# Layer norms of a decoder layer on VectorE: two-tile forms (broadcast reciprocal deviation, filled constant) in place of tensor-scalar forms

## The chip, the cores and the metric

The kernel runs on all 8 cores of one Trainium2 chip. Each core works on its own 16 of the 128 sequences; the cores exchange nothing. The metric is the device time in microseconds (us) of the slowest core. Engines are called by the names of the profile: PE (TensorE, with PEld for its weight loads), DVE (VectorE), ACT (ScalarE), POOL (GpSimd), SP (SyncE, which issues the DMAs).

## The reference

One pre-norm decoder layer in float32 on x of 128 sequences x 128 tokens x 256 features:

```python
def _layernorm(x, axis=-1, eps=1e-05):
    m = jnp.mean(x, axis=axis, keepdims=True)
    v = jnp.var(x, axis=axis, keepdims=True)
    return (x - m) / jnp.sqrt(v + eps)
...
    x = x + _L0_attn_ref(_layernorm(x, axis=-1), ...)             # causal, 16 heads, latent keys and values
    x = x + _L0_xattn_ref(_layernorm(x, axis=-1), ctx, ctx, ...)  # 16 heads, biases
    x = x + _L0_ffn_ref(_layernorm(x, axis=-1), ...)              # router top 2 of 8 experts, one shared
```

So each token is normalised three times over its 256 features. Inside the self attention a fourth, smaller norm runs over the 64 latent features.

## The kernel before

A core takes its 16 sequences as 8 blocks of 2 (`NSEQ`). A tile of activations is 128 partitions (tokens) x 2 sequences x 256 features in float32. For each block three norms are computed, called by their use: `self` (SELF_IN, source `x_in`), `cross` (CROSS_IN, source `x1`), `ffn` (FFN, source `x2`, in the trace `x_halves`); the last block's third norm is called `last` (LAST_FFN). That makes 24 norms a core.

One norm is a chain over two engines. On DVE, step "moments" (`measure`): two `bn_stats` (L1000), a tiny memset, two `bn_aggr` (L1005), and one instruction that adds EPS to the two variances of a token (L1008). On POOL, step "rstd": one `pow` with the exponents in `minus_half` (L767). Back on DVE, step "normalise": for each of the two sequences one instruction (L1016) that subtracts the mean and multiplies by the reciprocal deviation, both given as one value per partition. Then PE transposes the result (L1273) and ACT and DVE split it in two float16 halves (L839, L1021).

Blocks are software-pipelined. Each engine works through an order of steps that is written out by hand (the strings of `ORDER`, one letter per step, one string per engine), so steps of up to three blocks alternate on an engine and never overtake one another. Engines are coupled by semaphores alone: every producer counts up, every consumer waits for a count. The weights are loaded, scaled and split in two float16 halves (L828 on ACT, L978 on DVE) during the first 80 us.

Other lines that the prediction names: L797 and L805 are POOL's work on the rotary embedding (two inputs in SBUF, 128x512), L814 scales an expert's hidden values on POOL (`hidden_c`), L786 masks the causal probabilities on POOL (one input in SBUF), L1163 is DVE's row maximum of scores, L1130 forms the low halves of cross-attention queries and keys on DVE from a PSUM bank, a per-partition bias and a float16 tile, L1149 adds the value bias on DVE, L1110 normalises the latent, L1173 and L1176 split the row maxima, L1036 to L1061 are the router's arithmetic.

POOL begins the program by filling constants, the last of which raises the semaphore `constants_filled`; two selects behind them raise `constants_built`, for which PE waits before its first instruction.

Of the kernel before, what the change touches and what calls it, by code (L numbers as in the profile page):

```python
# [7 lines left out]
F32 = mybir.dt.float32  # L8
F16 = mybir.dt.float16
BF16 = mybir.dt.bfloat16  # L10
ALU = mybir.AluOpType
# [7 lines left out]
P = 128  # L19
BATCH, SEQ, D = 128, 128, 256  # L20
# [5 lines left out]
NSEQ = 2  # L26
# [20 lines left out]
EPS = 1e-5  # L47
# [8 lines left out]
SELF_IN, SELF_OUT, CONTEXT, CROSS_IN, CROSS_OUT, FFN, LAST_FFN, WEIGHTS, PADDING, WARM = range(10)  # L56
# [262 lines left out]
def decoder_layer(nc, x, ctxT, wide, expert_down, latent_weights, constants, rotary_table, out):  # L319
    ctx_stack = ExitStack()  # L320
    with ctx_stack:
        def sb(name, shape, dt):
            return ctx_stack.enter_context(nc.sbuf_tensor(name, shape, dt))
# [4 lines left out]
        def sem(name):  # L328
            return ctx_stack.enter_context(nc.semaphore(name))
# [24 lines left out]
        causal_bf = sb("causal_bf", [P, SEQ], BF16)  # L354
        earlier = sb("earlier", [P, EXPERTS, EXPERTS], F32)
        minus_half = sb("minus_half", [P, NSEQ], F32)


        NORMED = (SELF_IN, CROSS_IN, FFN, LAST_FFN)
# [2 lines left out]
        moments = {z: sb(f"moments_{tag[z]}", [P, NSEQ, 2], F32) for z in NORMED}  # L362
        variance = {z: sb(f"variance_{tag[z]}", [P, NSEQ], F32) for z in NORMED}
        rstd = {z: sb(f"rstd_{tag[z]}", [P, NSEQ], F32) for z in NORMED}
        x_in = sb("x_in", [P, NSEQ, D], F32)
        normed = {z: sb(f"normed_{tag[z]}", [P, NSEQ, D], F32) for z in (CROSS_IN, FFN)}
# [142 lines left out]
        constants_filled = sem("constants_filled")  # L509
# [64 lines left out]
        def ffn_block(z, b):  # L574

            return 0 if z == LAST_FFN else b
# [29 lines left out]
        def setup_of(z, b):  # L606
            return down_bank if (z, b) in EARLY_SETUP else setup_bank
# [4 lines left out]
        def _(sp):  # L612
# [47 lines left out]
            def load_chunk(n):  # L660

                if n >= STAGED:
                    sp.wait_ge(chunk_lo, n - 1)
                src, _, _ = chunk(n)
                tile, _ = staged(n)
                sp.dma_start(staging[tile][:, 0:src.shape[1]], src).then_inc(chunk_loaded[tile], 16)
# [74 lines left out]
        def _(pool):  # L741
            nc.gpsimd.memset(ident[:, :], 0.0)
            nc.gpsimd.memset(earlier[:, :, :], 1.0)
            for s in range(NSEQ):
                nc.gpsimd.memset(top_parts[s][:, :].bitcast(F32), 0.0)
            nc.gpsimd.memset(units[:, :].bitcast(F32), TOP_UNIT_TWICE)
            nc.gpsimd.memset(minus_half[:, :], -0.5).then_inc(constants_filled, 1)
            pool.wait_ge(constants_filled, 1)
            nc.gpsimd.affine_select(out=ident[:, :], in_=ident[:, :], compare_op=ALU.not_equal, fill=1.0,
# [11 lines left out]
            for z, kind, n, b in steps_of(POOL):  # L761
# [19 lines left out]
                if kind == "mask":  # L781
                    s, g = divmod(n, GROUPS)
# [191 lines left out]
        def _(dve):  # L974
# [6 lines left out]
            def hold(k):  # L981

                nc.vector.memset(wait_holder[:, k:k + 1], 0.0)

            def norm_source(b, z):
                return {SELF_IN: x_in, CROSS_IN: x1[b % 2], FFN: x2[b % 2], LAST_FFN: x2[b % 2]}[z]

            def measure(b, z):

                src = norm_source(b, z)  # L990
                if z == SELF_IN:
                    dve.wait_ge(x_loaded.sem, x_loaded.at(b))
                if z == CROSS_IN:
                    for s in range(NSEQ):
                        dve.wait_ge(residual_added[SELF_OUT][s].sem, residual_added[SELF_OUT][s].at(b))
                if z in FFNS:
                    for s in range(NSEQ):
                        dve.wait_ge(residual_added[CROSS_OUT][s].sem, residual_added[CROSS_OUT][s].at(b))
                for s in range(NSEQ):
                    last = nc.vector.bn_stats(stats[z][:, s, :], src[:, s, :])  # L1000
                last.then_inc(norm_steps[z].sem, 1)
                dve.wait_ge(norm_steps[z].sem, norm_steps[z].at(ffn_block(z, b), 1))
                hold(2 * NSEQ + NORMED.index(z))
                for s in range(NSEQ):
                    last = nc.vector.bn_aggr(moments[z][:, s, :], stats[z][:, s, :])  # L1005
                last.then_inc(norm_steps[z].sem, 1)
                dve.wait_ge(norm_steps[z].sem, norm_steps[z].at(ffn_block(z, b), 2))
                nc.vector.tensor_scalar(variance[z][:, :], moments[z][:, :, 1], EPS, None,  # L1008
                                        ALU.add).then_inc(norm_steps[z].sem, 1)

            def normalise(b, z):

                src = norm_source(b, z)
                dve.wait_ge(rstd_done[z].sem, rstd_done[z].at(ffn_block(z, b)))
                for s in range(NSEQ):
                    last = nc.vector.tensor_scalar(normed[z][:, s, :], src[:, s, :], moments[z][:, s, 0:1],  # L1016
                                                   rstd[z][:, s:s + 1], ALU.subtract, ALU.mult)
                last.then_inc(norm_done[z].sem, 1)

            def remainder(lo, src, hi):  # L1020
# [43 lines left out]
            for z, kind, n, b in steps_of(VECTOR):  # L1064
# [4 lines left out]
                if kind == "moments":  # L1069
                    measure(b, z)  # L1070
                if kind == "normalise":
                    normalise(b, z)
# [17 lines left out]
                if kind == "latent_moments":  # L1090

                    dve.wait_ge(latent_projected.sem, latent_projected.at(b))
                    for s in range(NSEQ):
                        last = nc.vector.bn_stats(lat_stats[:, s, :], setup_of(z, b)[:, s * LATENT:(s + 1) * LATENT])
# [3 lines left out]
                    for s in range(NSEQ):  # L1098
                        last = nc.vector.bn_aggr(lat_moments[:, s, :], lat_stats[:, s, :])
# [5 lines left out]
                if kind == "latent_normalise":  # L1105

                    dve.wait_ge(latent_rstd.sem, latent_rstd.at(b))
                    for s in range(NSEQ):
                        for k in range(2):
                            last = nc.vector.tensor_scalar(  # L1110
                                lat_twice[:, s, k, :], setup_of(z, b)[:, s * LATENT:(s + 1) * LATENT],
                                lat_moments[:, s, 0:1], lat_rstd[:, s:s + 1], ALU.subtract, ALU.mult)
# [7 lines left out]
                if kind in ("keys_lo", "queries_lo"):  # L1120
# [8 lines left out]
                    for m in range(KT):  # L1129
                        last = nc.vector.scalar_tensor_tensor(  # L1130
                            out=cross_qk_lo[:, m0 + m, :], in0=setup_of(z, b)[:, m * T:(m + 1) * T],
                            scalar=bias[:, m:m + 1], in1=cross_qk_hi[:, m0 + m, :],
                            op0=ALU.add, op1=ALU.subtract)
                    last.then_inc(done.sem, 1)
                if kind == "values_add":
# [12 lines left out]
                    for s in range(NSEQ):  # L1148
                        last = nc.vector.scalar_tensor_tensor(  # L1149
                            out=values[CROSS_OUT][h][:, s, :, 0:HD],  # L1150
                            in0=setup_of(z, b)[:, s * D:(s + 1) * D].rearrange("p (h d) -> p h d", h=HEADS),
                            scalar=1.0 / WS, in1=b3_sb[:, :].rearrange("p (h d) -> p h d", h=HEADS),
                            op0=ALU.mult, op1=ALU.add)
                    last.then_inc(values_ready[CROSS_OUT].sem, 1)

                if kind == "top":

                    s, g = divmod(n, GROUPS)
# [8 lines left out]
                if kind == "top_split":  # L1167
                    pb = phased(z, b)
                    if pb == 0:
# [7 lines left out]
                                                   op0=ALU.mult, op1=ALU.subtract).then_inc(top_steps[z][n].sem, 1)  # L1177
# [20 lines left out]
                if kind == "residual":  # L1198
# [3 lines left out]
                    if z == SELF_OUT:  # L1202
# [4 lines left out]
                        dst, src = x1[h], x_again  # L1207
                    else:
# [7 lines left out]
                        dst, src = x2[h], x1[h]  # L1216
                    nc.vector.scalar_tensor_tensor(
                        out=dst[:, n, :], in0=out_bank[n][:, D:2 * D], scalar=1.0 / WS, in1=src[:, n, :],
                        op0=ALU.mult, op1=ALU.add).then_inc(residual_added[z][n].sem, 1)
# [5 lines left out]
                if kind == "product":  # L1225

                    dve.wait_ge(f.tanh_done.sem, f.tanh_done.at(fb, n + 1))
                    if f.hidden_done.begun(fb, n):
                        dve.wait_ge(f.hidden_done.sem, f.hidden_done.at(fb, n))
                    nc.vector.scalar_tensor_tensor(out=f.gated[:, :], in0=f.tanh_sb[:, :], scalar=1.0,  # L1230
                                                   in1=f.gate_up_bank[n % 2][:, 0:T], op0=ALU.add,
                                                   op1=ALU.mult).then_inc(f.gated_done.sem, 1)
# [4 lines left out]
                    elif f.hidden_scaled.begun(fb, n - SHARED_TILES - 1):  # L1237
# [3 lines left out]
                                                   in1=f.gated[:, :], op0=ALU.mult,  # L1241
                                                   op1=ALU.mult).then_inc(f.hidden_done.sem, 1)
                if kind == "result":

                    dve.wait_ge(f.down_done.sem, f.down_done.at(fb))
                    if f.result_stored.begun(fb - 1):
                        dve.wait_ge(f.result_stored.sem, f.result_stored.at(fb - 1))
                    nc.vector.scalar_tensor_tensor(
                        out=f.result[:, :, :].rearrange("p s d -> p (s d)"), in0=f.down_bank[:, :],
                        scalar=1.0 / (WS * WS), in1=x2[b % 2][:, :, :].rearrange("p s d -> p (s d)"),  # L1250
                        op0=ALU.mult, op1=ALU.add).then_inc(f.result_done.sem, 1)
# [354 lines left out]
```

## Time and profile before

| | |
|---|---|
| time, median of 3 runs | 475.01 us (474.12 to 475.08) |
| the profiled execution's own time | 475.62 us |
| its span on the slowest core (core 1) | 473.9 us; the 8 cores 467.3 to 473.9 us |
| DVE busy on that core | 355.8 us (75%), 979 instructions |
| PE busy | 415.1 us (88%); weight loads 346.0 us (73%) |
| ACT, POOL busy | 252.7 us (53%), 231.1 us (49%) |
| chain that ended last, by engine | PE 37%, DVE 33%, issue 8%, POOL 8%, ACT 7%, DMA 3% |

The span is the time from the first to the last instruction of the core; 475.62 less 473.9, some 1.7 us, lies around it. "Busy" counts the durations of an engine's instructions. The chain is followed back from the last instruction, at each step to what released it or to the instruction before it on its engine; only what lies on it sets the end.

### The profile page before, as it was taken

The page shows a single profiled execution, that of the slowest core. Times are in us where ns is not written, and L with a number is a line of the kernel's source. Part 1 is how long each engine was busy: PE and PEld are TensorE (multiplying, and loading weights), DVE is VectorE, ACT ScalarE, POOL GpSimd, SP SyncE. Part 2 cuts the span into 40 slices and gives each one's busy share as a digit, 9 for nine tenths or more (in the row PEclk, how much of TensorE's full clock was granted, in tenths as well). Part 3 has the DMA queues.
Part 4 walks back from the last instruction along what each step waited for, and adds up shares of the span by engine and source line. Part 5 has one row for each costly group of instructions (what it writes and reads, how often), then busy time and mean ns, then how long its engine had stood idle before and what let it go on. Part 6 is the DMA issues. An engine that isn't in the chain of part 4 may idle for free.

```text
span 473.9 us, 12745 instructions; the slowest of 8 cores (467.3 to 473.9 us)
## 1 busy us (share of the span) xinstructions
PE 415.1 (88%) x4902; PEld 346.0 (73%) x4902; DVE 355.8 (75%) x979; ACT 252.7 (53%) x569; POOL 231.1 (49%) x308
## 2 busy tenths in 40 slices
PE   6666778877999989999999998997999998769995
PEld 6565567765878777887788777885878787657884
DVE  3678899999767889888997787687668776477443
ACT  3436456652577457746755476547563643533332
POOL 3667566230674563655366433843274324412764
PEclk9899989998999999999999999999999999998999
DMA  7666355311412120423142105310420051002201
GB/s 204 160 164 174 103 129 129 94 41 26 152 49 55 35 71 28 136 68 84 52 140 75 46 3 155 82 37 24 124 57 4 24 127 32 3 24 90 89 3 46
DMA packets 43849, 37.20 MB, mean 79 GB/s; under 512 B 5644, under 2 KB 40844, under 8 KB 42764
## 3 DMA queue, kind: packets, MB, share of 16 engines
q1 hardware_dynamic: 43788, 36.38, 28.0%
q8 instruction: 39, 0.64, 0.6%
q14 instruction: 22, 0.18, 0.1%
HBM read 21.38 MB, written 2.16 MB: 50 GB/s over the span
## 4 chain that ended last, share of the span: by engine, by line
PE 37%; DVE 33%; issue 8%; POOL 8%; ACT 7%; DMA 3%; SPq 1%; POOLq 0%; DVEq 0%; ACTq 0%
PE gate_up_bank L1264 11%; PE down_bank L1264 7%; DVE top_score L1163 5%; PE score_bank L1441 5%; PE setup_bank L1264 4%; DVE gated L1230 2%; POOL hidden_c L814 2%; POOL hidden_lo L819 2%; PE out_bank L1470 2%; DVE top_prompt L1163 2%; PE out_bank L1264 2%; DVE wide_lo L978 2%; DVE cross_qk_lo L1130 2%; DVE hidden L1240 2%; DVE lat_twice L1110 2%
## 5 line engine op out<-in xcount | busy, mean ns | idle before, releaser
L819 POOL TENSOR_TENSOR hidden_lo<-hidden_c,hidden_hi 128x256 f16<-128x256 f32 x70 | 47.0, 671 | 78.1 <-ACT hidden_hi L971 78.1
L1163 DVE TENSOR_REDUCE top_score<-score_bank 128x4 f32<-128x512 f32 x102 | 68.2, 685 | 13.9 <-PE score_bank L1441 13.4
L1264 PE MATMUL gate_up_bank<-xT_hi_ffn,wide_hi 128*128 128x256 f16 x280 | 77.6, 277 | 0.0
L1264 PE MATMUL gate_up_bank<-xT_hi_ffn,wide_lo 128*128 128x256 f16 x280 | 77.3, 276 | 0.0
L1264 PE MATMUL gate_up_bank<-xT_lo_ffn,wide_hi 128*128 128x256 f16 x280 | 77.3, 276 | 0.0
L936 ACT ACTIVATE probs<-score_bank 128x512 f32<-128x512 f32 x102 | 59.9, 599 | 19.0 <-PE score_bank L1441 18.1
L814 POOL TENSOR_TENSOR hidden_c<-hidden,coef_rows 128x256 f32<-128x256 f32 x56 | 40.8, 728 | 53.9 <-DVE hidden L1240 43.8
L971 ACT CAST hidden_hi<-hidden_c 128x256 f16<-128x256 f32 x70 | 28.4, 406 | 55.4 <-POOL hidden_c L814 52.7
L1230 DVE SCALAR_TENSOR_TENSOR gated<-tanh_sb,gate_up_bank 128x256 f32<-128x256 f32 x70 | 29.2, 417 | 31.2 <-ACT tanh_sb L957 30.4
L786 POOL TENSOR_SCALAR_AFFINE_SELECT probs<-probs 128x512 f32<-128x512 f32 x64 | 42.1, 671 | 16.3 <-ACT probs L936 16.1
L957 ACT ACTIVATE tanh_sb<-gate_up_bank 128x256 f32<-128x256 f32 x70 | 26.9, 384 | 22.9 <-PE gate_up_bank L1264 22.7
L1264 PE MATMUL down_bank<-down_hi,hidden_hi 128*128 128x256 f16 x112 | 30.8, 275 | 5.7 <-POOL hidden_lo L819 5.4
L797 POOL TENSOR_TENSOR rotary_parts<-rotary_parts 128x512 f32<-128x512 f32 x16 | 21.4, 1340 | 28.1 <-DVE rotary_parts L1086 28.1
L917 ACT CAST score_bank<-causal_bf 128x512 f32<-128x512 bf16 x48 | 28.3, 594 | 9.0 <-DVE top_score L1163 8.9
L1264 PE MATMUL down_bank<-down_hi,hidden_lo 128*128 128x256 f16 x112 | 30.5, 272 | 0.0
L1264 PE MATMUL down_bank<-down_lo,hidden_hi 128*128 128x256 f16 x112 | 30.5, 272 | 0.0
L1264 PEld LDWEIGHTS gate_up_bank<-xT_hi_ffn,wide_hi 128*128 128x128 f16 x280 | 27.7, 99 | 3.8 <-issue 1.0
L1264 PEld LDWEIGHTS gate_up_bank<-xT_hi_ffn,wide_lo 128*128 128x128 f16 x280 | 27.7, 99 | 3.7
L1264 PEld LDWEIGHTS gate_up_bank<-xT_lo_ffn,wide_hi 128*128 128x128 f16 x280 | 27.8, 99 | 2.9
L1441 PE MATMUL score_bank<-k_packed_selfo,q_packed_selfo 96*128 96x128 f16 x256 | 25.3, 222 | 2.8 <-ACT score_bank L917 1.9
L1240 DVE SCALAR_TENSOR_TENSOR hidden<-gate_up_bank,gated 128x256 f32<-128x256 f32 x56 | 23.8, 424 | 1.9
L1441 PE MATMUL score_bank<-k_packed_crosso,q_packed_crosso 96*128 96x128 f16 x248 | 23.0, 224 | 2.1 <-DVE top_score L1163 1.1
(289 smaller groups left out, 1214.4 us busy)
## 6 DMA issues: line engine op xcount, KB each, us to landing
coef_rows<-coef_scratch_ffn SPq DMA_DIRECT2D x7, 1024.0 KB, 6.7
x_in<-in_x SPq DMA_DIRECT2D x8, 256.0 KB, 4.1
ctxT_in<-in_ctxT SPq DMA_DIRECT2D x16, 128.0 KB, 2.6
x_again<-in_x SPq DMA_DIRECT2D x8, 256.0 KB, 4.6
q_packed_selfo<-self_qk_hi SPq DMA_DIRECT2D x64, 32.0 KB
k_packed_selfo<-self_qk_hi SPq DMA_DIRECT2D x32, 64.0 KB, 2.5
k_packed_crosso<-cross_qk_hi SPq DMA_DIRECT2D x32, 64.0 KB, 4.4
q_packed_crosso<-cross_qk_hi SPq DMA_DIRECT2D x32, 64.0 KB, 2.4
```

What stands on the lines that cost most here:

```text
L786: nc.gpsimd.affine_select(out=weights, in_=weights, compare_op=ALU.is_ge, fill=0.0, base=0, pattern=[[0, HG], [1, SEQ]], channel_multiplie ...
L814: nc.gpsimd.tensor_tensor(f.hidden_c[:, n % 2, :], f.hidden[:, n % 2, :], f.coef_rows[:, e, :], ALU.mult).then_inc(f.hidden_scaled.sem, 1)
L819: nc.gpsimd.tensor_tensor(f.hidden_lo[:, n % 2, :], f.hidden_c[:, n % 2, :], f.hidden_hi[:, n % 2, :], ALU.subtract).then_inc(f.hidden_lo_ ...
L917: nc.scalar.copy(banks[g % len(banks)][:, :].rearrange("p (h k) -> p h k", h=HG), causal_bf[:, :].unsqueeze(1).to_broadcast([P, HG, SEQ])) ...
L936: nc.scalar.activation(probs[s][:, g * HG:(g + 1) * HG, :], bank[:, :].rearrange("p (h q) -> p h q", h=HG), ACT.Exp, scale=SCORE_SCALE).th ...
L957: nc.scalar.activation(f.tanh_sb[:, :], f.gate_up_bank[n % 2][:, 0:T], ACT.Tanh, scale=0.5 / WS).then_inc(f.tanh_done.sem, 1)
L971: nc.scalar.copy(f.hidden_hi[:, n % 2, :], f.hidden_c[:, n % 2, :]).then_inc(f.hidden_hi_done.sem, 1)
L1163: nc.vector.reduce_max((top_prompt if b in PROMPT[z] else top_score)[s][:, heads:heads + HG], bank[:, :].rearrange("p (h k) -> p h k", h=H ...
L1230: nc.vector.scalar_tensor_tensor(out=f.gated[:, :], in0=f.tanh_sb[:, :], scalar=1.0, in1=f.gate_up_bank[n % 2][:, 0:T], op0=ALU.add, op1=A ...
L1240: nc.vector.scalar_tensor_tensor(out=dst, in0=f.gate_up_bank[n % 2][:, T:2 * T], scalar=0.5 / WS, in1=f.gated[:, :], op0=ALU.mult, op1=ALU ...
L1264: last = mm(dst, a, b, start=(n == 1 and not opened), stop=(closes and n == 3 * len(pairs)), skip_group_check=True)
L1441: last = mm(bank[:, k * SEQ:(k + 1) * SEQ], q, keys, start=(k == 0 and not masks), stop=not shifts, skip_group_check=True)
```

## The change

Both DVE instructions of a norm that take a tile and per-partition or constant scalars become forms that take two tiles. L1008 adds a tile `eps` (128x2, filled once by POOL) with `tensor_tensor`. L1016 becomes `scalar_tensor_tensor`: the mean stays a per-partition scalar, the reciprocal deviation becomes a second tile read with a broadcast along the 256 features. The first `measure` waits for `constants_filled`, since `eps` is filled by then. POOL has one more memset ahead of `constants_filled`. The latent's norm (L1103, L1110) stays as it is.

```diff
+        eps = sb("eps", [P, NSEQ], F32)
...
             nc.gpsimd.memset(units[:, :].bitcast(F32), TOP_UNIT_TWICE)
+            nc.gpsimd.memset(eps[:, :], EPS)
             nc.gpsimd.memset(minus_half[:, :], -0.5).then_inc(constants_filled, 1)
...
                 dve.wait_ge(norm_steps[z].sem, norm_steps[z].at(ffn_block(z, b), 2))
-                nc.vector.tensor_scalar(variance[z][:, :], moments[z][:, :, 1], EPS, None,
+                if z == SELF_IN and b == 0:
+                    dve.wait_ge(constants_filled, 1)
+                nc.vector.tensor_tensor(variance[z][:, :], moments[z][:, :, 1], eps[:, :],
                                         ALU.add).then_inc(norm_steps[z].sem, 1)
...
                 for s in range(NSEQ):
-                    last = nc.vector.tensor_scalar(normed[z][:, s, :], src[:, s, :], moments[z][:, s, 0:1],
-                                                   rstd[z][:, s:s + 1], ALU.subtract, ALU.mult)
+                    last = nc.vector.scalar_tensor_tensor(out=normed[z][:, s, :], in0=src[:, s, :],
+                                                          scalar=moments[z][:, s, 0:1],
+                                                          in1=rstd[z][:, s:s + 1].to_broadcast([P, D]),
+                                                          op0=ALU.subtract, op1=ALU.mult)
                 last.then_inc(norm_done[z].sem, 1)
```

## Rows read from the trace of the kernel before

**Rows 1.** The page: busy time by engine, and the chain by engine.

```profile
PE 415.1 (88%) x4902; PEld 346.0 (73%) x4902; DVE 355.8 (75%) x979; ACT 252.7 (53%) x569; POOL 231.1 (49%) x308
PE 37%; DVE 33%; issue 8%; POOL 8%; ACT 7%; DMA 3%; SPq 1%; POOLq 0%; DVEq 0%; ACTq 0%
```

**Rows 2.** Instructions of L1016 and L1008: duration ns min/median/max, first and last start.

```profile
L1016 DVE TENSOR_SCALAR x_in<-x_in,moments_self,rstd_self x16: 403/407/821, 6.4 to 247.4; 128x256 f32<-128x256 f32 x16
L1016 DVE TENSOR_SCALAR normed_cross<-x,moments_cross,rstd_cross x16: 403/409/1356, 61.2 to 383.7; 128x256 f32<-128x256 f32 x16
...
L1008 DVE TENSOR_SCALAR variance_self<-moments_self x8: 169/170/995, 5.4 to 241.7; 128x2 f32<-128x2 f32 x8
```

**Rows 3.** Groups of DVE instructions by form: busy us, mean ns of one, idle before.

```profile
L1130 DVE SCALAR_TENSOR_TENSOR cross_qk_lo<-setup_bank,b_scaled,cross_qk_hi 128x256 f16<-128x256 f32 x26 | 11.3, 476 | 0.9 <-ACT cross_qk_hi L895 0.9
L1110 DVE TENSOR_SCALAR lat_twice<-setup_bank,lat_moments,lat_rstd 128x64 f32<-128x64 f32 x32 | 8.8, 336 | 1.2 <-POOL lat_rstd L791 1.1
L1149 DVE SCALAR_TENSOR_TENSOR values_crosso<-setup_bank,constants_sb 128x256 f32<-128x256 f32 x12 | 4.5, 418 | 1.0 <-PE setup_bank L1264 1.0
L1094 DVE BATCH_NORM_STATS2 lat_stats<-setup_bank 128x6 f32<-128x64 f32 x16 | 2.8, 218 | 0.4 <-PE setup_bank L1264 0.2
L1045 DVE TENSOR_TENSOR greater_ffn<-logits_ffn 128x64 bf16<-128x64 f32 x14 | 3.1, 221 | 0.2
L1061 DVE SCALAR_TENSOR_TENSOR coef_ffn<-rank_ffn,router_probs_ffn 128x16 f32<-128x16 f32 x7 | 1.2, 176 | 0.2
L1039 DVE TENSOR_TENSOR shifted_logits_ffn<-logits_ffn,top_logit_ffn 128x16 f32<-128x16 f32 x7 | 1.2, 175 | 0.2
```

**Rows 4.** The chain, in order of time: start us, us, what.

```profile
2.27 6.14 DMA x_halves<-in_latent_weights
...
61.31 1.60 DVE normed_cross L1016 x2
77.77 0.95 DVE variance_self L1008
...
107.23 0.87 DVE cross_qk_lo L1130 x2
...
147.32 0.74 DVE normed_cross L1016 x2
...
167.64 0.76 DVE values_crosso L1149 x2
...
171.59 0.36 DVE variance_ffn L1008
...
173.10 0.84 DVE normed_ffn L1016
...
206.44 1.14 DVE x_in L1016 x2
...
223.86 0.45 DVE variance_ffn L1008
...
416.78 0.75 DVE normed_ffn L1016 x2
```

**Rows 5.** Timeline of core 1 at 206 us: start us, us, engine, line, operation.

```profile
206.44 1.14 DVE L1016 TENSOR_SCALAR x_in<-x_in,moments_self,rstd_self 128x256 f32<-128x256 f32 x2
206.61 0.82 POOL L814 TENSOR_TENSOR hidden_c<-hidden,coef_rows 128x256 f32<-128x256 f32 x1 [0.64 <-DVE hidden L1240]
```

**Rows 6.** Timeline of core 7 at 432 us.

```profile
431.91 0.73 POOL L814 TENSOR_TENSOR hidden_c<-hidden,coef_rows 128x256 f32<-128x256 f32 x1 [1.99 <-issue]
...
432.39 0.27 DVE L1039 TENSOR_TENSOR shifted_logits_last<-logits_last,top_logit_last 128x16 f32<-128x16 f32 x1
```

**Rows 7.** L1176, two inputs in SBUF: duration ns min/median/max.

```profile
L1176 DVE SCALAR_TENSOR_TENSOR top_parts<-top_score,top_parts x26: 174/174/605, 108.8 to 407.2; 128x16 f16<-128x16 f32 x26
```

**Rows 8.** Timeline of the start: POOL, then DVE.

```profile
1.24 0.10 POOL L747 MEMSET minus_half<- 128x2 f32 x1
...
5.38 0.17 DVE L1008 TENSOR_SCALAR variance_self<-moments_self 128x2 f32<-128x2 f32 x1
```

## The prediction

> **What bounds the kernel now.** I read the page's busy times and its chain first, then the spans of the cores, then the two changed lines with their minimum, median and maximum, then DVE's groups by form, then the chain in order of time, and at last the timeline of DVE and POOL around every long instance of the changed lines. No engine is full: PE is busy 88% of the span, DVE 75%, and the chain that ended last runs 37% of its length over PE and 33% over DVE [rows 1]. So this is a web of four engines in fixed orders, and DVE time counts where it lies on the chain. The chain in order of time shows where that is. It passes through L1016 in 10 of the 24 norms of core 1; the first and the last of them, at 61.31 and 416.78 us, and two between are in [rows 4]. It passes through L1008 eleven times.
>
> The changed lines have a floor and a tail [rows 2]. L1016 takes 403 to 409 ns from minimum to median, but up to 1356; L1008 takes 170 ns, but up to 995, for two elements. The tail is a wait inside the instruction. At 206.44 us two instances of L1016 take 1.14 us together instead of 0.74 [rows 4, 5]: POOL's `hidden_c` was issued at 206.61 while the first ran, held back to 0.82 us, then the second DVE instruction ended 0.15 us after it (206.44 + 1.14 = 207.58 against 206.61 + 0.82 = 207.43). One of the two always waits for the other. On core 1 four pairs of L1016 (excess 0.36 to 0.94 us, 2.1 us in all) and four instances of L1008 (2.0 us in all) are hit.
>
> **L1016, no contention (20 pairs).** Removed is a 128x256 instruction of 403 to 409 ns that has one tile input and two per-partition scalars. It is cheap for its length: L1110, the same form from PSUM, needs 336 ns for 64 elements [rows 3], so 192 elements more cost only some 70 ns. The new form is a two-tile instruction of 256 elements with one per-partition scalar. L1130 is exactly that, with PSUM in place of one SBUF input: 476 ns [rows 3]. L1149, the same two-tile form with a constant scalar, takes 418, so the per-partition scalar costs 58 ns; the latent's two cost about 118 (336 against the 218 ns of `bn_stats` over the same 64 elements). What counts is the pair: 0.74 us for two L1016, 0.87 us for two L1130, 0.76 us for two L1149 [rows 4]. I take L1130's, +0.13 us a pair. The ends: +0.02 (the scalar is free here, L1149) and +0.67 (below, half pace).
>
> The Trainium skill ("VectorE: DVE Perf Modes", section on the perf-mode tier table) says that fp32 `tensor_scalar` from SBUF to SBUF runs at twice the pace of a two-tile instruction, since the latter has no port left for a second element. The low price per element in L1016 agrees. By that factor of two alone an instruction would gain 128 x 0.96 = 123 ns, a pair 0.25 us and the chain 2.5 us, an estimate from the page; the pair rows, in which one of two per-partition scalars goes away too, give 0.13 us and 1.3 us.
>
> **L1016 under contention (4 pairs on core 1).** In [rows 5] the second instruction ends 0.15 us behind POOL's. In the new form POOL gets its turn when a longer first instruction ends, 476 - 404 = 72 ns later, and the second has its longer run still to do: about 0.13 us more behind POOL's end. So +0.20 us instead of +0.13, and POOL's own instruction +0.07. Three of the four (61.31, 173.10, 206.44 us) are on the chain [rows 4].
>
> **Does the contention stay?** The new form has two SBUF inputs. L1176, a two-tile instruction with both inputs in SBUF, takes 174 ns and once 605 [rows 7], while POOL scaled `hidden_c`. L1039, whose second input is a broadcast along the innermost dimension as the new one's is, takes 175 ns [rows 3], but 274 ns on core 7, where it began at 432.39 with POOL's L814 running from 431.91 to 432.64: it ended at 432.66 [rows 6]. So both the two-tile form and the broadcast wait for POOL. I keep all the waits. The skill's page "SBUF — State Buffer", section "Who interferes with whom", states the same lock for an instruction with two SBUF inputs against a GpSimd one that reads SBUF, and for the two-port form against any; memsets apart, every POOL instruction here reads SBUF.
>
> **L1008 (24 instances).** 170 ns before [rows 2]; the nearest two-tile ones are L1039's 175 ns for 16 elements and L1061's 176 [rows 3], less 14 elements at the 0.96 ns that L1045 against L1039 gives ((221 - 175) / 48): 162 ns. Between -8 and +5 ns an instance, eleven on the chain: 0.0 to -0.1 us. I take 0; its waits for POOL stay by the same argument.
>
> **Start.** One more memset of 0.10 us on POOL, ahead of the two selects that PE waits for; PE then only warms up, and the chain's beginning is the load of the latent weights, 2.27 to 8.41 us [rows 4]. The first L1008 is at 5.38 us and `constants_filled` at 1.34 [rows 8], so the added wait is met 4 us earlier. Nothing. Without that cover it would be 0.1 us. No DMA and no queue is moved.
>
> **Sum.** DVE gets 20 x 0.13 + 4 x 0.20 = 3.4 us busier (355.8 to about 359). On the chain: 7 x 0.13 + 3 x 0.20 = 1.5 us. Since the orders are fixed and nothing else gets shorter, this path is at least so much longer; the other 14 pairs eat slack, and POOL's held instructions (about ten a core begin during an L1016, each up to 0.07 us later) reach PE by way of L814. I add 0.2 us. What waits longer is PE's transpose L1273 behind `normalise`, and all of DVE's order behind it, above all the row maxima L1163. The profiled execution's 475.6 us (473.9 span, 1.7 around) becomes 477.3; it stood 0.6 us over the median, so the median goes from 475.0 to 476.7 us, +0.36%.
>
> **Rivals.** A measurement of this kernel can tell about 0.2% (1 us) from nothing.
>
> (A) The scalar costs nothing when both tiles are in SBUF: 0.76 us a pair as L1149, +0.02 x 10 = 0.2 us, 475.2 us. For it: no row has SBUF, SBUF and a per-partition scalar together. Against it: the scalar costs in both forms that have it, L1130 and L1110.
>
> (B) Faster. The new form escapes POOL's lock. Then the waits on the chain go: 0.86 + 0.78 + 0.18 + 0.42 + 0.40 + 0.27 = 2.9 us (61.31, 77.77, 171.59, 173.10, 206.44, 223.86 us) [rows 4], less 10 x 0.13: 1.6 us faster, 473.4 us. It decides as soon as more than 1.3 us of waits go. For it: the page of the skill names fewer POOL instructions for the two-tile form than for the two-port one, and no row shows a two-tile instruction against the mask L786, which has a single SBUF input (171.59, 223.86 us, 0.45 us together). Against it: [rows 6, 7], with L797 and L814 behind the rest.
>
> (C) Two float32 tiles in SBUF run at half pace. 256 elements at 0.96 ns more: 246 ns an instruction, +0.13 + 0.5 = 0.6 to 0.67 us a pair, some 15 us of DVE and at least 10 x 0.65 = 6.5 us on the chain: 482 us or more. Against it: L1061 is such an instruction and takes 176 ns as L1039 does; at half pace its 16 elements would make 191 [rows 3]. The skill's "Vector Engine (DVE) Microarchitecture Reference", section "Points that are easy to get wrong", says that this form with two non-bf16 SBUF sources halves throughput. By that the time would be this rival's.
>
> (D) The added time is on this core's chain but the end moves by less than 1 us, as another core, whose chain meets fewer norms, becomes the slowest: about 475.8. The cores' spans lie as close as 1.4 us (core 7 at 472.5), but all of them run the same orders with the same instruction lengths.
>
> **Chances.** Forecast 0.62 (its own range 475.9 to 478.2), A 0.15, B 0.10, C 0.05, D 0.08. Slower by over 0.2% (above 475.96): C and nearly all of the forecast, 0.61. Same: A, most of D and an edge of the forecast, 0.28. Faster: B and a little noise under A, 0.11. The range leaves out C and B's core: 474.4 to 478.7.
>
> **What the profile after would show.** L1016 as a two-tile instruction of 470 to 480 ns at the minimum (A: 415 to 430; C: above 700), pairs of 0.87 us; its maxima still 0.8 to 1.4 us beside a POOL instruction (B: none above 500); L1008 between 160 and 175 ns with maxima near 1 us; DVE busy about 359 us; L814 and L797 on POOL with a slightly longer tail. I am wrong if L1016 is at its expected size and the end has not moved: then a slack that the chain doesn't show has taken 1.5 us.

## The result, and the profile after

The changed kernel takes 477.67 us (median of 19 runs, 475.22 to 481.45) against 475.08 us for the kernel before in the same comparison. The ratio is 1.0057, 95% interval 1.0039 to 1.0074: 2.7 us slower, between 1.9 and 3.5. The forecast was 1.7 us slower, below the middle and just outside the low end of that interval, though 477.67 lies in the range of times. In some executions the cores of one die show a granted clock of 0.82 to 0.96 where the others show 0.98 or so, and the time is 11 to 37 us longer: these count in the medians given in microseconds, here and below, but not in the ratios, and what a change costs is taken from its ratio.

The profiled execution took 475.22 us (span 473.5 on core 5), the lowest of the 19, so its length tells nothing here; its rows do. First the page, busy time and the chain by engine, against [rows 1]:

```profile
PE 416.2 (88%) x4902; PEld 345.9 (73%) x4902; DVE 358.3 (76%) x979; ACT 252.6 (53%) x569; POOL 231.7 (49%) x309
DVE 37%; PE 36%; POOL 8%; issue 8%; ACT 7%; DMA 2%; SPq 1%; POOLq 0%; DVEq 0%; ACTq 0%
```

DVE is 2.5 us busier between these two cores (over all 8 cores the mean goes from 354.9 to 358.3 us, 3.4 more), and its part of the chain has grown from 33% to 37%. Next the changed instructions, duration ns min/median/max (L1020 was L1016, L1012 was L1008), against [rows 2]:

```profile
L1020 DVE SCALAR_TENSOR_TENSOR x_in<-x_in,moments_self,rstd_self x16: 474/478/947, 6.0 to 251.0; 128x256 f32<-128x256 f32 x16
L1020 DVE SCALAR_TENSOR_TENSOR normed_cross<-x,moments_cross,rstd_cross x16: 474/478/1489, 63.9 to 385.8; 128x256 f32<-128x256 f32 x16
...
L1012 DVE TENSOR_TENSOR variance_self<-moments_self,eps x8: 160/164/976, 5.0 to 245.2; 128x2 f32<-128x2 f32 x8
```

The two-tile form takes 474 to 478 ns for 403 to 409, and its tail is there as before: the longest take 947 and 1489 ns, for 821 and 1356. The add takes 160 ns at the minimum for 169, and still waits up to 0.98 us. The pair that waits for `hidden_c` is seen again, on core 5, against [rows 5]:

```profile
209.48 1.34 DVE L1020 SCALAR_TENSOR_TENSOR x_in<-x_in,moments_self,rstd_self 128x256 f32<-128x256 f32 x2
209.65 0.89 POOL L816 TENSOR_TENSOR hidden_c<-hidden,coef_rows 128x256 f32<-128x256 f32 x1 [0.64 <-DVE hidden L1246]
```

1.34 us instead of 1.14, and POOL's instruction 0.89 instead of 0.82. And the two-tile add also waits for the mask, which has one input in SBUF; no row that was read of the kernel before showed a two-tile instruction beside it. The mask starts at 226.87 and lasts 0.63 us, until 227.50; the add, begun at 227.10, ends at 227.52:

```profile
226.87 0.63 POOL L788 TENSOR_SCALAR_AFFINE_SELECT probs<-probs 128x512 f32<-128x512 f32 x1
227.10 0.42 DVE L1012 TENSOR_TENSOR variance_ffn<-moments_ffn,eps 128x2 f32<-128x2 f32 x1
```

Last the chain in order of time (start us, us, what) on core 5, against [rows 4]:

```profile
63.97 1.81 DVE normed_cross L1020 x2
...
101.16 0.79 DVE normed_cross L1020 x2
...
149.58 0.88 DVE normed_cross L1020 x2
...
209.48 1.34 DVE x_in L1020 x2
...
228.35 0.89 DVE normed_ffn L1020 x2
...
296.18 0.95 DVE normed_cross L1020
...
417.61 0.89 DVE normed_ffn L1020 x2
```

Seven of its pieces stand here. Counted over the whole chain, it passes through 15 norms of 24 on core 5 and through 15 or 16 on every core; before it was 10 on core 1 and 11 on the others. New on it against core 1 before are the cross norms at 101 and 296 us, the ffn norm at 228 us, the self norm at 58 us and the `last` norm at 430 us (the chains of the other cores had that one already). So the end is now set by paths that meet more norms than the recorded one did.

### The profile page after: what moved, and what is told of

The parts are those of the page before. It is cut to its first block, busy times and chain, and to the rows that moved or that the text cites. A ratio compares the mean times of both kernels' runs of the same rounds, so it can differ in the third digit from the quotient of the medians.

```text
span 473.5 us, 12747 instructions; the slowest of 8 cores (468.1 to 473.5 us)
## 1 busy us (share of the span) xinstructions
PE 416.2 (88%) x4902; PEld 345.9 (73%) x4902; DVE 358.3 (76%) x979; ACT 252.6 (53%) x569; POOL 231.7 (49%) x309
## 4 chain that ended last, share of the span: by engine, by line
DVE 37%; PE 36%; POOL 8%; issue 8%; ACT 7%; DMA 2%; SPq 1%; POOLq 0%; DVEq 0%; ACTq 0%
PE gate_up_bank L1270 9%; PE down_bank L1270 7%; DVE top_score L1169 6%; PE score_bank L1447 5%; PE setup_bank L1270 5%; DVE gated L1236 2%; POOL hidden_c L816 2%; DVE top_prompt L1169 2%; DVE wide_lo L980 2%; POOL hidden_lo L821 2%; PE out_bank L1476 2%; DVE rotary_parts L1092 2%; PE out_bank L1270 2%; DVE cross_qk_lo L1136 2%; PE out_bank L1312 2%
## 5 line engine op out<-in xcount | busy, mean ns | idle before, releaser
L1270 PE MATMUL gate_up_bank<-xT_hi_ffn,wide_hi 128*128 128x256 f16 x280 | 76.4, 273 | 0.0
L1270 PE MATMUL gate_up_bank<-xT_hi_ffn,wide_lo 128*128 128x256 f16 x280 | 76.3, 272 | 0.0
L1270 PE MATMUL gate_up_bank<-xT_lo_ffn,wide_hi 128*128 128x256 f16 x280 | 76.2, 272 | 0.0
L816 POOL TENSOR_TENSOR hidden_c<-hidden,coef_rows 128x256 f32<-128x256 f32 x56 | 41.0, 732 | 51.9 <-DVE hidden L1246 50.1
L799 POOL TENSOR_TENSOR rotary_parts<-rotary_parts 128x512 f32<-128x512 f32 x16 | 21.1, 1322 | 29.4 <-DVE rotary_parts L1092 29.4
L944 ACT COPY outT<-out_bank 128x512 f32<-128x512 f32 x32 | 18.6, 582 | 11.8 <-PE out_bank L1476 11.7
```

Of the source, the lines that this page charges most:

```text
L816: nc.gpsimd.tensor_tensor(f.hidden_c[:, n % 2, :], f.hidden[:, n % 2, :], f.coef_rows[:, e, :], ALU.mult).then_inc(f.hidden_scaled.sem, 1)
L1270: last = mm(dst, a, b, start=(n == 1 and not opened), stop=(closes and n == 3 * len(pairs)), skip_group_check=True)
```

## The experiments

Each is compared with the kernel before on the same chip. Theory 1 (length): what costs is the time from the release of a norm's normalise step (GpSimd's `pow`, or the end of VectorE's work before it) to the end of the pair. Theory 2 (port): what costs is the two-tile form's use of the port shared with POOL. Theory 3: the small edits cost.

**One part alone.** The variance's part:

```diff
+        eps = sb("eps", [P, NSEQ], F32)
...
+            nc.gpsimd.memset(eps[:, :], EPS)
...
-                nc.vector.tensor_scalar(variance[z][:, :], moments[z][:, :, 1], EPS, None,
+                if z == SELF_IN and b == 0:
+                    dve.wait_ge(constants_filled, 1)
+                nc.vector.tensor_tensor(variance[z][:, :], moments[z][:, :, 1], eps[:, :],
                                         ALU.add).then_inc(norm_steps[z].sem, 1)
```

> Only the variance's constant is changed (filled tile, two-tile add); normalise keeps its old form. Theory 1 (length: the cost is the longer normalise pair, 0.14 us each): no change, ratio 0.999 to 1.001, the add 160 to 165 ns instead of 170. Theory 2 (port: what costs is the two-tile form's use of the port shared with POOL, in the norm's wait and in POOL's): no change either, as the waits of the add stay as they were. Theory 3 (the small edits: the extra constant, the first wait, the other add): about +1 us, 1.002.

Measured 1.0005 (0.9987 to 1.0024), 475.13 us. No change that can be told.

The other part, normalise:

```diff
-                    last = nc.vector.tensor_scalar(normed[z][:, s, :], src[:, s, :], moments[z][:, s, 0:1],
-                                                   rstd[z][:, s:s + 1], ALU.subtract, ALU.mult)
+                    last = nc.vector.scalar_tensor_tensor(out=normed[z][:, s, :], in0=src[:, s, :],
+                                                          scalar=moments[z][:, s, 0:1],
+                                                          in1=rstd[z][:, s:s + 1].to_broadcast([P, D]),
+                                                          op0=ALU.subtract, op1=ALU.mult)
```

> Only the normalise form is changed; the variance keeps its immediate constant. Theories 1 and 2: the whole cost is here, +2.7 us, ratio 1.004 to 1.007. Theory 3: about 1.6 us, 1.003.

Measured 1.0059 (1.0034 to 1.0084), 477.39 us. The whole cost is here; theory 3 falls.

**The two-tile form without the per-partition scalar.**

```diff
-                    last = nc.vector.tensor_scalar(normed[z][:, s, :], src[:, s, :], moments[z][:, s, 0:1],
-                                                   rstd[z][:, s:s + 1], ALU.subtract, ALU.mult)
+                    last = nc.vector.tensor_tensor(normed[z][:, s, :], src[:, s, :],
+                                                   rstd[z][:, s:s + 1].to_broadcast([P, D]), ALU.mult)
```

> normalise as a two-tile multiply with the broadcast reciprocal deviation and no per-partition scalar; the subtraction of the mean is left out. Theory 1: the instruction takes 415 to 425 ns, the pair 0.76 us, +0.02 us a norm, so the time is that of before, 1.000 to 1.001. Theory 2: the form uses the port as the changed one does, so most of the cost is here as well, +1.5 us or more.

Measured 1.0013 (0.9992 to 1.0034), 475.51 us. The form waits for POOL as the changed one does in the self and cross norms, but its median is 60 ns shorter:

```profile
L1016 DVE TENSOR_TENSOR normed_cross<-x,rstd_cross x16: 415/418/1486, 62.2 to 385.1; 128x256 f32<-128x256 f32 x16
L1016 DVE TENSOR_TENSOR normed_ffn<-x_halves,rstd_ffn x14: 418/422/425, 108.2 to 417.0; 128x256 f32<-128x256 f32 x14
```

So two tiles in float32 and a broadcast cost 418 ns, and the per-partition scalar the other 60. In the ffn norms its longest takes 425 ns, so one wait that the change has there (up to 900 ns) is missing, some 0.4 us. Nearly the same waits and a fifth of the cost speak for length; the interval's upper end, 1.6 us, still leaves room for part of theory 2.

**A delay that reads nothing.** The old normalise form stays, and a memset of an unused tile goes ahead of every pair:

```diff
                 dve.wait_ge(rstd_done[z].sem, rstd_done[z].at(ffn_block(z, b)))
+                nc.vector.memset(delay[:, 0:N], 0.0)
                 for s in range(NSEQ):
```

First as two memsets of one column, then with N = 128:

> The kernel before with two memsets of one column put ahead of every normalise pair (some 0.13 us of VectorE time a norm that reads nothing). Theory 1: the same as the longer pair, +1.7 to +2.7 us, 1.0035 to 1.0057. Theory 2: clearly less than the change, +0.5 to +1 us, since the tail of contended pairs stays as before.

> The kernel before with one memset of 128 columns of an unused tile ahead of every normalise pair: the two memsets of one column had overlapped with the pair's start and added next to nothing, this one should delay the pair by 0.13 to 0.16 us without reading anything. Theory 1 (length): as the normalise change alone, +2 to +3 us, 1.004 to 1.006. Theory 2 (port): half of that at most, below 1.003.

Measured 1.0000 (0.9986 to 1.0014) and 1.0005 (0.9992 to 1.0018). Both missed what theory 1 was said to give, and the second met what was said of theory 2 (below 1.003). The trace says why this doesn't decide for theory 2. The kernel before, in the cross norm at 147 us (start us, us), and the one with N = 128 in the same norm:

```profile
146.58 0.71 POOL L767 TENSOR_TENSOR rstd_cross<-variance_cross,minus_half 128x2 f32<-128x2 f32 x1 [2.87 <-DVE variance_cross L1008]
147.32 0.74 DVE L1016 TENSOR_SCALAR normed_cross<-x,moments_cross,rstd_cross 128x256 f32<-128x256 f32 x2 [0.82 <-POOL rstd_cross L767]
```

```profile
146.06 0.71 POOL L768 TENSOR_TENSOR rstd_cross<-variance_cross,minus_half 128x2 f32<-128x2 f32 x1 [2.87 <-DVE variance_cross L1009]
146.86 0.17 DVE L1016 MEMSET delay<- 128x128 f32 x1 [0.88 <-POOL rstd_cross L768]
146.94 0.60 DVE L1018 TENSOR_SCALAR normed_cross<-x,moments_cross,rstd_cross 128x256 f32<-128x256 f32 x2
```

From the end of `pow` to the end of the pair it is 148.06 - 147.29 = 0.77 us in the first and 147.54 - 146.77 = 0.77 in the second. The memset is hidden: the pair behind it takes 0.60 us instead of 0.74. So these two had delayed next to nothing (11 and 3 ns in the median norm, table below), and decide nothing. The dose had to be set by this length, not by the memset's own.

With N = 512, then 256, then 314:

> The same with 512 columns, some 0.53 us a norm, 12.8 us of VectorE time in all. Theory 1 with nearly all norms counting (four fifths of VectorE's added time, as in the change): +10 us, 1.021. Theory 1 with only the norms of the recorded chain (10 of 24): +5.3 us, 1.011, or more once slack is used up. If delays in front of normalise hid themselves: below 1.008.

> The kernel before with a memset of 256 columns ahead of every normalise pair. 128 columns had hidden in the pair's own start (release to end of pair 0.773 us as before), 512 added 0.35 us (1.12 us). 256 should add about 0.14 us, the same as the changed form does (0.915 against 0.771 us). Theory 1 (length alone): +2.2 to +3.2 us, 1.005 to 1.007. Theory 2 (the two-tile form's use of the port): at most half of that, below 1.003.

> The kernel before with a memset of 314 columns ahead of every normalise pair. From the release to the end of the pair the kernel before takes 0.771 us, 256 columns made it 0.855 (only +0.084 us, 2.0 us a core, and the time stayed within 0.2%), 512 made it 1.120, so 314 should make it 0.915, the value of the changed form, with the old instructions and their port use. Theory 1 (length alone): the time of the change, +2.7 us, 1.004 to 1.007. Theory 2 (port): clearly less, 1.000 to 1.003.

The last of the three in the same norm, and the changed kernel in it:

```profile
145.75 0.71 POOL L768 TENSOR_TENSOR rstd_cross<-variance_cross,minus_half 128x2 f32<-128x2 f32 x1 [2.87 <-DVE variance_cross L1009]
146.59 0.32 DVE L1016 MEMSET delay<- 128x314 f32 x1 [0.92 <-POOL rstd_cross L768]
146.83 0.55 DVE L1018 TENSOR_SCALAR normed_cross<-x,moments_cross,rstd_cross 128x256 f32<-128x256 f32 x2
```

```profile
148.83 0.71 POOL L769 TENSOR_TENSOR rstd_cross<-variance_cross,minus_half 128x2 f32<-128x2 f32 x1 [2.86 <-DVE variance_cross L1012]
149.58 0.88 DVE L1020 SCALAR_TENSOR_TENSOR normed_cross<-x,moments_cross,rstd_cross 128x256 f32<-128x256 f32 x2 [0.82 <-POOL rstd_cross L769]
```

Both take 0.92 us from the end of `pow` (146.46 to 147.38, 149.54 to 150.46). The table adds, for each kernel, the time from release (or the end of DVE's instruction before, if later) to the end of the pair over the 24 norms, as a mean of the 8 cores, less the 19.6 us of the kernel before:

| kernel | one norm, median ns | 24 norms, us more | ratio (95%) |
|---|---|---|---|
| two memsets of one column | 782 | 0.3 | 1.0000 (0.9986 to 1.0014) |
| memset 128 | 774 | 0.15 | 1.0005 (0.9992 to 1.0018) |
| two tiles, no mean | 794 | 0.6 | 1.0013 (0.9992 to 1.0034) |
| memset 256 | 855 | 2.0 | 1.0005 (0.9987 to 1.0022) |
| normalise only | 915 | 3.6 | 1.0059 (1.0034 to 1.0084) |
| the change | 915 | 3.8 | 1.0057 (1.0039 to 1.0074) |
| memset 314 | 916 | 3.9 | 1.0049 (1.0027 to 1.0072) |
| memset 512 | 1360 | 12.3 | 1.0235 (1.0213 to 1.0257) |

Equal length gives equal time within the intervals, with the old form or the new: 314 columns cost 2.3 us (1.3 to 3.4), the change 2.7 (1.9 to 3.5). The chains agree: with 314 columns they pass through 13 to 16 norms of a core, with 128 columns through 10 or 11 as before. Theory 2 as it stood, at most 1.003, is not ruled out by the interval's lower end of 1.0027, but the middle is the change's. The first 2 us in the norms cost next to nothing (memset 256, at most 1.0 us), where theory 1 was said to give 2.2 to 3.2 for a length that the trace then showed to be only 0.085 us a norm (here too the time is as was said of theory 2, but for half the length that it was said for); the next 1.8 us cost about 2, the rest 8 to 9. In the 512 kernel part of the length is POOL's: with a later second instruction POOL gets in first more often (13 of 24 norms of core 0 are above 1.3 us, against 1 of 24 before; the 1.12 us of the expectations is the value of the norms that it leaves alone).

**Which norms count.** The same memset of 512 columns, in one kind of norm only:

```diff
+                if z in (SELF_IN,):    # or (CROSS_IN,), or FFNS
+                    nc.vector.memset(delay[:, 0:512], 0.0)
```

> The memset of 512 columns ahead of the 8 self norms alone. All 24 together cost 11 us. If each norm counts alike: 3.7 us, 1.008. By the recorded chain (self 4 of its 10 norms) 4.4 us, 1.009.

> The same ahead of the 8 cross norms alone. Alike: 3.7 us, 1.008. By the recorded chain (cross 2 of 10): 2.2 us, 1.005.

> The same ahead of the 8 ffn and last norms alone. Alike: 3.7 us, 1.008. By the recorded chain (4 of 10): 4.4 us, 1.009.

Measured: self 1.0029 (1.0006 to 1.0051), 1.4 us (0.3 to 2.4) for 3.3 us more in the norms; cross 1.0085 (1.0057 to 1.0113), 4.0 us (2.7 to 5.4) for 4.6; ffn with `last` 1.0085 (1.0053 to 1.0117), 4.0 us (2.5 to 5.6) for 4.2. The recorded chain of before passes 4 self norms and 2 cross norms, and had the order of the two the wrong way round: self pays two fifths of its length, cross seven eighths. For self both forecasts, all alike and by the chain, miss; for cross the one by the chain does; ffn fits both. These are shares of a delay of 0.4 to 0.6 us a norm. Taken as fixed they would make 2.9 us of the change, whose norms are longer by 1.3 (self), 1.4 (cross) and 1.15 us (ffn and `last`), but also 1.5 us of memset 256, which cost at most 1.0: they don't hold for the smallest delays.

**The opposite direction.** The addition is left out, so EPS is not added, and `pow` reads the variance of `bn_aggr`:

```diff
-                dve.wait_ge(norm_steps[z].sem, norm_steps[z].at(ffn_block(z, b), 2))
-                nc.vector.tensor_scalar(variance[z][:, :], moments[z][:, :, 1], EPS, None,
-                                        ALU.add).then_inc(norm_steps[z].sem, 1)
...
-                    nc.gpsimd.tensor_tensor(rstd[z][:, :], variance[z][:, :], minus_half[:, :],
+                    nc.gpsimd.tensor_tensor(rstd[z][:, :], moments[z][:, :, 1], minus_half[:, :],
```

> The variance's addition is left out (EPS is not added) and GpSimd raises bn_aggr's variance to the power itself: one VectorE instruction of 170 ns and one semaphore turn less in each norm, and none of the waits of 0.2 to 1.0 us that the add has for GpSimd. Theory 1: VectorE time in the norm is paid at four fifths, so 24 x 0.2 = 4.8 us plus up to 2 us of waits give -4 to -5 us, 0.990. With only the chain's instances: -2 to -3 us, 0.995.

Measured 0.9973 (0.9957 to 0.9989), 472.56 us: 1.3 us faster (0.5 to 2.0), a third of what theory 1 was said to give and less than the 2 to 3 us of the chain's instances. The page:

```profile
PE 413.1 (88%) x4902; PEld 344.3 (73%) x4902; DVE 349.4 (74%) x955; ACT 252.2 (54%) x569; POOL 229.9 (49%) x308
```

DVE lost 6.4 us of busy time, about 3 us of it on the recorded chain. That the rest is held by other paths is the likely reason; no run shows which. No version was found that computes the whole reference and beats the kernel before.

## Why the prediction came out as it did

- **The new form's length: held.** 476 ns was taken from L1130; 474 to 478 was measured. The pair went from 0.74 to 0.88 us (0.87 forecast). That the per-partition scalar has a price holds too: 418 ns without it, 478 with it. Rival A (the scalar is free) and rival C (half pace, above 700 ns) are refuted by L1020's median. The sentence of the Trainium skill behind C, in "Vector Engine (DVE) Microarchitecture Reference", section "Points that are easy to get wrong", is not borne out: this form with both float32 tiles in SBUF takes 474 to 478 ns, as long as L1130's 476 with one of them in PSUM [rows 3].
- **The waits stay: held.** The pair at 209 us is 0.20 us longer and POOL's instruction 0.07 us, both as forecast. L816 (before L814) has its longest at 901 ns on core 5, for 824 before; for L799 (before L797) the longer tail that was forecast is not there, 1919 ns for 1914. Rival B fell also where the rows of before were silent, at the mask. The Trainium skill's rule in "SBUF — State Buffer", section "Who interferes with whom" (a DVE instruction with two SBUF inputs contends with a GpSimd instruction that reads SBUF), agrees with both rows, the add's 0.42 us and the pair's 1.34: `hidden_c` and the mask both read SBUF.
- **L1008 and the start: held.** 160 ns for 170, and 1.0005 for that part alone. The median of 160 to 164 ns by kind of norm is within 2 of the 162 worked out.
- **The sum on DVE: held.** 3.4 us more was worked out; DVE's busy time grew by 3.4 us in the mean of the 8 cores (by 2.5 between the two slowest, with 4 and 5 waiting pairs), the norms' length by 3.8 us.
- **The step that failed is the term for the norms off the chain.** It was 0.2 us for 14 pairs and the held POOL instructions (put at about ten a core; 12 to 14 begin during an L1016). With 1.5 us for the chain the rest of 2.7 is 1.2 us (0.4 to 2.0). The working took the slack of the other norms for granted from one chain. The runs showed little of it under the cross norms (seven eighths of a delay of 0.6 us a norm is paid, though only two were on the chain), and the chain after passes 15 or 16 norms instead of 10 or 11. 15 pairs at 0.14 us, four of them waiting ones with 0.06 more, are 2.3 us: that is the most by which this path can have grown through the longer pairs, so as far as they alone decide, the end moved by something between 1.5 and 2.3 us, and 2.3 lies within the measured interval. That the chain's own sum is a lower bound is borne out so far: no delay had its whole interval below it. The range of times held because it was wide enough for the missing microsecond, and not because this term was right.
- **Rival D** (another core becomes the slowest, the end moves by less than 1 us) is refuted by the time.

What stays open: whether the port adds a few tenths of a microsecond beyond length, which the intervals of the change and of the 314 columns can't tell, and why exactly the first 0.085 us in each norm is nearly free (by the chain it should cost 0.9 us, inside its interval of -0.6 to 1.0).

## What to carry to other kernels

When an instruction gets longer in a web of engines with fixed orders, the recorded chain gives the least it can cost, not the cost: count all instances too, and expect a value in between that nears the whole as slack is used up (11.1 of 12.3 us with 512 columns). Here it was 1.5 by the chain, 3.8 by all, 2.7 measured. For a gain it is the other way round: 3 us off the chain gave 1.3. Price a form by the nearest row with the same operand kinds, per-partition scalars counted one by one, and check an artificial delay by the length that it adds in the trace before reading its time.

## What the runs showed of the hardware

- A short instruction ahead of a pair of L1016 is hidden. A memset of 128 columns (0.17 us) moved the pair's end by 3 ns in the median; the pair's own span went from 0.74 to 0.60 us. Whether the per-partition scalars are what makes room for it is not shown: no run has a memset ahead of a form without them.
- A two-tile instruction waits inside itself for a POOL instruction that reads a single tile in SBUF (the mask: add 0.42 us instead of 0.16), even for two elements, and a broadcast second input spares nothing: 418 ns, tail 1486.
- At 256 float32 elements from SBUF to SBUF, two per-partition scalars and one tile take 404 to 409 ns, two tiles 418, two tiles and one scalar 478. The dear combination is the last.
